# First mixture's routing and scatters moved into the units of the cross attention before it; output addition moved to the head of its unit

**Profile.** The page is one execution under the profiler, slowest core; times in us unless marked ns, Lnnn a source line. Parts: engine busy times, 40 slices in busy tenths (PEclk is TensorE's granted clock), DMA queues, the critical chain, the costliest instruction groups (busy, mean ns, idle before and its releaser), DMA issues.

```text
span 3749.5 us, 82277 instructions
## 1 busy us (share of the span) xinstructions
PE 3068.5 (82%) x24738; PEld 2411.8 (64%) x24738; DVE 2509.9 (67%) x7115; ACT 1949.8 (52%) x5709; POOL 1467.7 (39%) x1584
## 2 busy tenths in 40 slices
PE   4999799999999998439919999899975654999980
PEld 3666688888888887327707777566653332777760
DVE  6777677666667675447776777799965566444448
ACT  3555577777777776213354444455543321444448
POOL 2222211111111110766604444466646665555550
PEclk9999899999999998559959999899977776999995
DMA  7000000000000001123230000000011112222227
GB/s 191 13 11 11 10 6 6 6 6 6 5 6 6 5 3 40 53 70 88 85 92 1 0 0 0 24 23 22 23 55 47 47 48 72 76 76 78 77 78 213
DMA packets 185214, 157.34 MB, mean 42 GB/s; under 512 B 42480, under 2 KB 160704, under 8 KB 184768
## 3 DMA queue, kind: packets, MB, share of 16 engines
q1 hardware_dynamic: 159552, 101.32, 9.9%
q0 software_dynamic: 25344, 52.15, 4.2%
HBM read 89.58 MB, written 63.79 MB: 41 GB/s over the span
## 4 chain that ended last, share of the span: by engine, by line
PE 69%; DVE 15%; issue 6%; POOL 4%; DMA 2%; ACT 2%; SPq 2%; DVEq 1%; ACTq 0%; POOLq 0%
PE PS L1516 7%; PE PS L1535 7%; PE PS L636 6%; PE PS L605 6%; POOL moe_slots L1435 4%; PE PS L614 3%; PE PS L203 3%; PE PS L227 2%; PE PS L1526 2%; PE PS L928 2%; PE PS L213 2%; PE PS L941 2%; PE PS L178 2%; PE PS L1507 2%; PE PS L917 2%
## 5 line engine op out<-in xcount | busy, mean ns | idle before, releaser
L1610 POOL DMA_INDIRECT moe_results<-moe_Y,moe_target x408 | 393.0, 963 | 314.2 <-ACT moe_Y L1602 206.0
L1435 POOL DMA_INDIRECT moe_slots<-moe_rows,moe_where x384 | 374.6, 976 | 203.5 <-issue 114.0
L738 DVE TENSOR_REDUCE cross_top<-PS 128x4 f32<-128x512 f32 x256 | 176.8, 691 | 285.5 <-PE PS L605 284.5
L682 ACT ACTIVATE cross_E<-PS,cross_neg_top 128x128 f32<-128x128 f32 x1024 | 360.4, 370 | 1.4 <-DVE cross_neg_top L744 1.4
L1516 PE MATMUL PS<-moe_expert_w,moe_xT 128*128 x816 | 317.3, 471 | 0.0
L636 PE MATMUL PS<-cross_B,cross_CT 128*128 128x128 f32 x2048 | 274.2, 277 | 50.7 <-DVE X L766 50.7
L1535 PE MATMUL PS<-moe_expert_w,moe_HT 128*128 (+1 forms) x1632 | 312.0, 298 | 0.2
L636 PEld LDWEIGHTS PS<-cross_B,cross_CT 128*128 128x128 f32 x2048 | 260.5, 191 | 78.9 <-issue 63.2
L295 ACT ACTIVATE l_E<-l_E 128x512 f32<-128x512 f32 x256 | 161.6, 631 | 233.9 <-DVE l_E L358 232.2
L1139 POOL TENSOR_TENSOR linear_Q_own<-linear_Q,own 128x256 f32<-128x256 f32 x256 | 163.6, 668 | 303.2 <-ACT linear_K L1012 218.1
L605 PE MATMUL PS<-cross_KVT,cross_QA 128*128 128x128 f32 x2048 | 270.7, 275 | 1.9 <-ACT cross_E L682 1.2
(11 more groups left out here) (317 smaller groups left out, 8273.2 us busy)
## 6 DMA issues: line engine op xcount, KB each, us to landing
moe_XS<-moe_slots SPq DMA_DIRECT2D x408, 64.5 KB
moe_YL<-moe_results SPq DMA_DIRECT2D x64, 256.0 KB, 2.9
moe_YL<-moe_results SPq DMA_DIRECT2D x64, 128.0 KB, 2.0
moe_results<-moe_Y,moe_target POOLq DMA_INDIRECT x408
moe_slots<-moe_rows,moe_where POOLq DMA_INDIRECT x384, 2.3
craw<-in_ctx SPq DMA_DIRECT2D x32, 128.0 KB, 2.7
cross_C<-in_ctx SPq DMA_DIRECT2D x64, 64.0 KB, 2.2
l_cn<-in_ctx SPq DMA_DIRECT2D x16, 256.0 KB, 2.7
```

What stands on the lines that cost most here:

```text
L682: act.activation(E[:, u % E_RING, part], PS[:, S_BANK + u % 2, part], ACT.Exp, scale=SCALE, bias=neg_top[:, u % 2, p:p + 1], accum_out=tot ...
L738: dve.tensor_reduce(out=top[:, u % 2, :], in_=by_head(PS[:, S_BANK + u % 2, :]), axis=AX.X, op=ALU.max)\
L1435: pool.indirect_dma_start(out=rows_dram[:, :], out_offset=bass.IndirectOffsetOnAxis(ap=where[:, g % ROWS_RING, j, k:k + 1], axis=0), in_=r ...
L1610: pool.indirect_dma_start(out=y_dram[:, :], out_offset=bass.IndirectOffsetOnAxis(ap=target[:, x % Y_RING:x % Y_RING + 1], axis=0), in_=Y[: ...
```

**Starting point.**

- median of 3 runs: 3759.49 us (3757.08 to 3764.1)
- profiled execution: 3751.25 us; span 3749.5 us
- PE busy: 3068.5 us (82%)
- DVE busy: 2509.9 us (67%)
- ACT busy: 1949.8 us (52%)
- POOL busy: 1467.7 us (39%)

**Reference program.**

```python
def _L0_xattn_ref(x, latents, ...):
    x = layer_norm(x, ln_m_g, ln_m_b); lat = layer_norm(latents, ln_l_g, ln_l_b)
    q = lat @ Wq
    k, v = jnp.split(jnp.concatenate([x, lat], axis=1) @ Wkv, 2, axis=-1)   # 16 heads of 64
    attn = jax.nn.softmax(jnp.einsum('bhid,bhjd->bhij', q, k) * 64 ** -0.5, axis=-1)
    out = jnp.einsum('bhij,bhjd->bhid', attn, v)
    return merge_heads(out) @ Wout

def _L0_ffn_ref(x, router_w, router_b, w1, b1, w2, b2):                      # E = 8, K = 2
    probs = softmax(x @ router_w + router_b); top-2 experts of each token, weights normalised
    rank of each (token, expert) in the order of tokens; those past the capacity get no weight
    y = sum over the two experts of weight * (gelu(x @ w1[e] + b1[e]) @ w2[e] + b2[e])
```

**Patch.** The first mixture's routing is no longer a stage of its own. It is cut into nine batches (seven of 8 tiles, two of 4), and each batch is spread over units of the cross attention, from the unit after its last tile was added: layer norm scales by a VectorE chain of 22 links (no ScalarE), rows by GpSimd, transposes, logits and ranks by TensorE in the bank of the preparation steps, the picking chain in portions of 4 to 11 links per unit, scatters one in a unit, four in eight units (two in a unit after unit 256). The units' loops run on until the last scatter. The addition of a tile to x goes from the end of VectorE's unit to its head. The rows ring has two buffers in place of three. The second mixture keeps its own stage. The attention rows are still normalised by VectorE. Core of the diff:

```diff
@@ -517,7 +517,7 @@
     return s
 
 
-def cross_attention(st, w, ctx_dram):
+def cross_attention(st, w, ctx_dram, routing):
...
@@ -638,21 +638,28 @@
         if quarter == 3:
             mm.then_inc(out_ready, 1)
 
+    LAST = max(UNITS + OUT, routing.last_unit + 1)
+
     def pe(eng, start=None, start_count=0):
         eng.wait_ge(start, start_count)
         for q in range(NSTEP):
             prep_pe(eng, 0, q)
         eng.wait_ge(prep_copied, NSTEP)
-        for u in range(UNITS + OUT):
+        done = NSTEP
+        for u in range(LAST):
             if exists(u):
                 scores_pe(eng, u)
             if exists(u - TURN):
                 transpose_pe(eng, u - TURN)
             for half in range(2):
                 for sp, q in steps(u, half):
+                    if half == 0:
+                        routing.bank_read_pe(eng, u - 1)
                     prep_pe(eng, sp, q)
+                    done += 1
                 if half == 0 and exists(u - VALUES):
                     values_pe(eng, u - VALUES)
+            routing.unit_pe(eng, u, PREP_BANK, prep_copied, done)
             if exists(u - OUT):
                 out_pe(eng, u - OUT)
 
@@ -693,7 +700,7 @@
     def act(eng):
         for q in range(NSTEP):
             prep_act(eng, 0, q)
-        for u in range(UNITS + VALUES):
+        for u in range(LAST):
             if exists(u - TURN):
                 pT_act(eng, u - TURN)
             for half in range(2):
@@ -703,12 +710,14 @@
                     exp_act(eng, u)
             if exists(u - VALUES):
                 o_act(eng, u - VALUES)
+            routing.unit_act(eng, u)
 
     def norm(eng, sp, t, kinds):
 
         n = 2 * sp + t
         if t == 0 and kinds[0] == 0:
             after(eng, kv_ready, sp)
+            after(eng, lat_split, 2 * sp)
             eng.wait_ge(c_loaded[sp % 2], 32 * (sp // 2 + 1))
         for kind in kinds:
             src, scale, shift = ((st.X[:, n, :], st.scale, st.shift), (C[:, sp % 2, t, :], st.c_scale, st.c_shift))[kind]
@@ -725,11 +734,6 @@
     def by_batch(v):
         return v.rearrange("p (t b q) -> p t b q", b=2, q=64)
 
-    def norm_of(eng, u):
-        sp, x = u // 8 + 2, u % 8
-        if exists(u) and 1 <= x <= 4 and sp < SUPERS4:
-            norm(eng, sp, (x - 1) // 2, ((x - 1) % 2,))
-
     def by_head(v):
         return v.rearrange("p (h k) -> p h k", h=4)
 
@@ -768,11 +772,19 @@
         dve.wait_ge(x_done, n + 1)
         dve.bn_stats(st.stats[:, n, :], st.X[:, n, :]).then_inc(stats_done, 1)
 
+    def norm_of(eng, u):
+        sp, x = u // 8 + 2, u % 8
+        if exists(u) and 1 <= x <= 4 and sp < SUPERS4:
+            norm(eng, sp, (x - 1) // 2, ((x - 1) % 2,))
+
     def dve(eng):
         for sp in range(2):
             for t in range(2):
                 norm(eng, sp, t, (0, 1))
-        for u in range(UNITS - 4 + ADD + 1):
+        routing.start_dve(eng)
+        for u in range(LAST):
+            if (u - ADD) % 4 == 0 and exists(u - ADD):
+                x_dve(eng, u - ADD)
             if exists(u):
                 top_dve(eng, u)
             if exists(u):
@@ -783,9 +795,9 @@
             if exists(u - TURN):
                 split_dve(eng, u - TURN)
             norm_of(eng, u)
-            if (u - ADD) % 4 == 0 and exists(u - ADD):
-                x_dve(eng, u - ADD)
+            routing.unit_dve(eng, u, stats_done, PREP_BANK)
         eng.wait_ge(stats_done, TILES)
+        eng.wait_ge(normed, 8 * SUPERS4)
 
     def pool(eng):
         gain, bias = (v[:, :, :].unsqueeze(1).to_broadcast([128, 2, 2, 128]) for v in (w.gain, w.bias))
@@ -797,6 +809,8 @@
             after(eng, prep_mm, NSTEP * (sp - 2) + 1)
             eng.wait_ge(scaled, sp + 1)
             eng.tensor_tensor(out=kv, in0=rows, in1=bias, op=ALU.add).then_inc(kv_ready, 1)
+
+        def split(sp):
             high, low = KV_high[:, sp % SPLIT_RING, :, :].bitcast(R), KV_low[:, sp % SPLIT_RING, :, :].bitcast(R)
             after(eng, o_ready, 8 * (sp - SPLIT_RING + 1))
             eng.wait_ge(kv_ready, sp + 1)
@@ -814,13 +828,22 @@
             eng.tensor_tensor(out=by_batch(low).bitcast(R), in0=lat_of(sp), in1=by_batch(high), op=ALU.subtract)\
                .then_inc(lat_split, 1)
 
-        affine(0)
-        latents(0)
-        affine(1)
-        for sp in range(1, SUPERS4):
-            latents(sp)
-            if sp + 1 < SUPERS4:
-                affine(sp + 1)
+        for sp in range(2):
+            affine(sp)
+            split(sp)
+            if sp == 0:
+                latents(0)
+        routing.start_pool(eng)
+        for u in range(LAST):
+            sp, x = divmod(u, 8)
+            if x == 1 and sp + 1 < SUPERS4:
+                latents(sp + 1)
+            if sp + 2 < SUPERS4:
+                if x == 5:
+                    affine(sp + 2)
+                if x == 6:
+                    split(sp + 2)
+            routing.unit_pool(eng, u)
...
-def routed_experts(st, tag, w, experts, picks, hidden, gated, scales_count, capacity=None, out_dram=None):
+def routed_experts(st, tag, w, experts, picks, hidden, gated, scales_count, batches, capacity=None, out_dram=None,
+                   route_mem=None, own_mem=None):
 
     nc, sem = st.nc, lambda name: st.sem(f"{tag}_{name}")
     s = Engines()
     E, K = experts, picks
     TB = 8
-    BATCHES = TILES // TB
+    BATCHES = len(batches)
+
+    beside = route_mem is not None
     REGION = TOKENS + 128
     SPARE = E * REGION
     NB = TOKENS * K // 128 + E
@@ -1165,36 +1191,52 @@
     SHARED = 3
     WIDTH = 2 * hidden if gated else hidden
     STRIDE = w.stride
-    XS_RING, Y_RING, YL_RING, H_RING, FLIGHT, BODY, ROWS_RING, NTH = 8, 8, 4, 4, 4, 8, 3, 34
+    XS_RING, Y_RING, YL_RING, H_RING, FLIGHT, BODY, NTH = 8, 8, 4, 4, 4, 8, 34
+    ROWS_RING, XNT_RING = (2, 1) if beside else (3, 2)
...
+    def rows_pool(pool, g, x):
+        if x == 0:
+            after(pool, scattered[g % ROWS_RING], scattered_until(g))
+            pool.wait_ge(normed, NORM_LINKS * (g + 1))
+        for j in range(4 * x, 4 * x + 4):
+            n = batches[g][0] + j
+            pool.tensor_scalar(rows[:, g % ROWS_RING, j, :, 0:DIM], st.X[:, n, :].unsqueeze(1).to_broadcast([128, K, DIM]),
+                               scale[:, n:n + 1], shift[:, n:n + 1], ALU.mult, ALU.add).then_inc(rows_ready, 1)
+
...
+    def turned_dve(dve, g, x, bank):
+        dve.wait_ge(xT_ready, batches[g][0] // 4 + x + 1)
+        after(dve, logits_ready, g - XNT_RING + 1)
+        dve.tensor_copy(XNT[:, g % XNT_RING, x, :], PS[:, bank, :]).then_inc(xT_copied, 1)
...
+    def batch_dve(dve, g, bank):
+
+        done, first, T = [0], batches[g][0], batches[g][1]
+        PAUSES = (3, 9, 15, PICKS_MADE, PICKS_MADE + 7, PICKS_MADE + 11)
 
         def link(ins):
             done[0] += 1
             ins.then_inc(picked, 1)
             dve.wait_ge(picked, LINKS * g + done[0])
+            if beside and done[0] in PAUSES:
+                yield
 
...
+        yield from link(dve.tensor_tensor(out=slot_, in0=rank, in1=region_of[:, :].unsqueeze(1).to_broadcast([128, T, E]),
                                op=ALU.add))
         for k in range(K):
+            for value, out in ((slot_, where_f[:, 0:T, k]), (route_, weight[:, first:first + T, k])):
+                yield from link(dve.tensor_tensor(out=product_, in0=hits[:, k, 0:T, :], in1=value, op=ALU.mult))
+                yield from link(dve.tensor_reduce(out=out, in_=product_, axis=AX.X, op=ALU.add))
+        after(dve, scattered[g % ROWS_RING], scattered_until(g))
+        dve.tensor_copy(rows[:, g % ROWS_RING, 0:T, :, DIM].bitcast(INT32), ids[:, first:first + T, :]).then_inc(placed, 1)
+        dve.tensor_copy(where[:, g % ROWS_RING, 0:T, :], where_f[:, 0:T, :]).then_inc(placed, 1)
+        yield from link(dve.tensor_reduce(out=batch_sum[:, :], in_=chosen_.rearrange("p t e -> p e t"), axis=AX.X, op=ALU.add))
+        yield from link(dve.tensor_tensor(out=before_batch[:, :].bitcast(R), in0=before_batch[:, :], in1=batch_sum[:, :], op=ALU.add))
+
+    def scatter_pool(pool, g, j, k):
+        if j == 0 and k == 0:
+            pool.wait_ge(placed, 2 * g + 2)
+            pool.wait_ge(rows_ready, batches[g][0] + batches[g][1])
+        pool.indirect_dma_start(
+            out=rows_dram[:, :], out_offset=bass.IndirectOffsetOnAxis(ap=where[:, g % ROWS_RING, j, k:k + 1], axis=0),
+            in_=rows[:, g % ROWS_RING, j, k, :], in_offset=None).then_inc(scattered[g % ROWS_RING], 16)
+
+
+
+    NORM_LINKS = 6 + 3 + 12 + 1
+
+    def norm_dve(dve, g):
+        first, T = batches[g]
+        done = [0]
+
+        def link(ins):
+            done[0] += 1
+            ins.then_inc(normed, 1)
+            dve.wait_ge(normed, NORM_LINKS * g + done[0])
+            if done[0] % 6 == 0:
+                yield
+        stats = st.stats[:, first:first + T, :]
+        me, mo = stats[:, :, 1], stats[:, :, 4]
```

(237 more changed lines are left out.)

141 lines of the change are left out of this document (78 added, 63 removed).

**After the run.** The edit saved 3.5% of the run time.

The changed kernel took 3630.32 us (median, 3629.61 to 3632.73) against 3760.46 us before (median of four runs): ratio 0.9654, 95% interval 0.9640 to 0.9669, 130 us less. The profiled execution's span went from 3749.5 to 3627.9 us, 121.6 us less; the profiled execution of the kernel before was the shortest of its runs here, so the medians say a little more than the traces.

The account below looks back on a forecast made before the run. TensorE was taken to bound the cross attention, and a serial stretch of 190 us, mostly scatters, to lie between the layers: 3759 - 140 - 50 + 35 + 30 = about 3635 us, range 3595 to 3690.

Parts of the forecast that it names:

- The serial stretch: Last projection to first expert block's rows: 190 us, mostly 128 scatters, removed except a 50 us tail; gain 140 us.
- a tail of 50 us: After the last projection: links 16 us, rows to ranks 8, eight scatters or tables and pads 20, two DMAs 5.
- The norm links: In the tail of the last batches: about 22, with 43 picking links, at 0.25 us each, 16 us together.
- The addition at the head: Cross attention units: frees most of TensorE's wait for x, 0.2 us in 256 units, gain 50 us.
- The price inside the units: Cross attention units with routing: 35 us of added TensorE work plus 30 us of stalls on TensorE's path.
- 35 of TensorE's work: Inside the units: logits, some 15 us at full clock, plus transposes and ranks, together 35 us.
- 30 of stalls: On TensorE's path: VectorE portions of 1.5 us or more against 1.1 us slack, plus shared bank waits, 30 us.
- The way to the slower side: Routing units: VectorE bound, slowed by GpSimd, 0.9 us lost in each of 250 units, 225 us; slower given 0.04.

Follow-up runs that it names:

- the chain spread: Changed kernel with the picking chain of the first five batches in portions of 2 to 4 links over twelve units, not 4 to 11 over seven: 3611.73 us.

**Why the prediction was right.**

The forecast was about 3635 us; measured 3630.3 us. (A unit is one batch element with eight heads of the cross attention; a batch is the routing of eight tiles; a link is one small operation of a chain in which each waits for the one before.) The main cause of the gain is that the serial routing between the cross attention and the expert blocks no longer stands by itself: from the last projection to the first block's start there were 188.8 us before and there are 43.0 us after. With the routing moved alone, and the addition to x left at the end of its unit, the kernel took 3683.8 us against 3762.3 us. The second part is the addition at the head of the unit, which alone gave 3694.6 us against 3762.3 us.

Term by term:

- **The serial stretch, forecast to shrink from 190 to a tail of 50 us: right.** By the same marks (rows of the first block landed) it is 47.3 us. What the tail consists of was right in the main. From the last projection 8.1 us go to the rest of the batch before, its scatters, and the wait until GpSimd comes to the last rows; 6.3 us to rows, transposes and logits; 9.1 us to the last picking chain; 23.8 us to counts, tables, pads and loads. The norm links, which the forecast counted, hide beside the scatters of the batch before, which it did not. The scatters of the last batch hide beside the tables, where scatters were the bound before: 128 of them, nearly all on the chain.
- **The addition at the head, forecast at 50 us: right in kind, a little small.** Alone it brought the end of the cross attention forward by 60.4 us: 2.0 us for each eight units, where the visible wait was 0.2 us a unit. With the routing in place it is worth 55.7 us there (1551.1 against 1495.4 us), since eight units with routing work get back only 1.1 us (norm links) or 1.3 us (picking) of it; with picking, VectorE is the bound there.
- **The price inside the units, forecast at 65 us (35 of TensorE's work, 30 of stalls): right in kind, too small by 15.** With the addition at the head in both kernels, the routing makes the cross attention 80.1 us longer (1415.3 to 1495.4 us). Each full batch of eight tiles costs 10.7 us: eight units with norm links and transposes take 34.2 us and eight with logits and picking 36.3 us, where eight free ones take 29.9 us; 4.6 us more came from half clock in two batches.
- **What that price consists of: the two terms were near, and two things were missing.** TensorE's busy and idle time inside the stage tell them apart, first with the addition moved alone, then in the changed kernel (stretch, us, busy time and number of PE, PEld, DVE, ACT, POOL, granted clock, DMA share, GB/s):

```profile
484.20:1415.30 931.10, 930.62 (x7334) 877.25 (x7332) 690.62 (x1602) 775.78 (x2757) 172.06 (x176) 1.00 0.02 5
```

```profile
483.40:1495.40 1012.00, 978.42 (x7584) 909.11 (x7582) 811.17 (x2101) 774.66 (x2764) 320.24 (x348) 0.99 0.04 12
```

  TensorE's added matmuls measure 1.7 us of logits, 1.2 of transposes and 1.1 of ranks a batch at full clock, near 4.0 us, or 30 us for the 60 tiles that are routed inside the stage; 35 were forecast. Its idle time grew from 0.5 to 33.6 us, 20.1 us of it waits for VectorE's probabilities; 30 were forecast as stalls. Not in the sum were the 4.6 us at half clock, and some 13 us of busy time that no added matmul accounts for. The profile models the ends of matmuls, so these may be waits too; that is not shown.
- **Whose price it is.** When transposes and logits were issued twice, 2.9 us more a batch, the cross attention grew by 16.3 us of some 21 us of added matmuls, so TensorE's own work shows for the most part. VectorE's portions of six or seven links on top of a unit that already holds 2.2 to 3.4 us of VectorE's work make four units in a row last 19.7 us, where the same four take 14.5 us with the addition moved alone. When the picking of five batches was cut finer, without less work, the kernel took 3611.7 us, 19 us under the changed one.
- **The way to the slower side, VectorE as the bound and GpSimd in its way, exists, but in few units.** Of 32 units 16 run at the free pace of 29.9 us for eight, though scatters lie in them too. The loss is 80 us, not the 225 us that would have been needed.

That the sum came out within 5 us owes something to chance: the price inside the units was 15 us too low, while the addition gave 6 to 10 us and the tail 3 us more than forecast, and the stages behind the change took 4.5 us more in the profiled execution of the changed kernel (2089.5 against 2085.0 us). Why is open; between 2085.0 and 2090.5 us lie those stages in all six kernels, and runs of the kernel before differ by more than that (3752 to 3772 us in one set). So an error of 5 us is as small as these measurements can tell.

**What to carry to other kernels.**

A serial stage of small dependent operations can be moved into a stage that another engine bounds, for the price of the units in which it makes its own engine the bound: count that engine's busy time unit by unit and not over the stage (VectorE was 80% busy on average here, but 18.4 of 19.7 us in four units of 32). Cut such a chain so that each portion fits in the slack of one unit; the same links in portions of about three instead of six gave back 16 us, 4.6 us of it because the granted clock no longer fell. And put an operation that another engine waits for into the idle time ahead of a wait that its engine has in any case: moving one addition from the tail to the head of its unit was worth 60 us in the traces (68 us of 3762 by the medians).

**What the runs showed of the hardware.**

VectorE's operations stretch while GpSimd computes on SBUF. The same links of the changed kernel that take 0.23 us elsewhere took 0.94 and 1.18 us when GpSimd's tensor operations ran; first VectorE's timeline, then GpSimd's (start, us, engine, line):

```profile
917.52 0.94 DVE L1442 TENSOR_TENSOR moe_hits<-prio,moe_best 128x64 f32<-128x64 f32 x1
918.50 0.20 DVE L1446 CAST moe_chosen<-moe_hits 128x64 fp32r<-128x64 f32 x1
918.73 1.18 DVE L1447 SCALAR_TENSOR_TENSOR moe_left<-moe_hits,moe_left 128x64 f32<-128x64 f32 x1
...
920.92 1.02 DVE L748 TENSOR_SCALAR cross_neg_top<-cross_top 128x4 f32<-128x4 f32 x1
```

```profile
917.06 1.32 POOL L808 TENSOR_TENSOR cross_rows_now<-cross_rows_now,cross_gain 128x512 f32<-128x512 f32 x1 [11.46 <-DVE cross_rows_now L727]
918.53 1.30 POOL L811 TENSOR_TENSOR cross_KV<-cross_rows_now,cross_bias 128x512 f32<-128x512 f32 x1
919.96 0.61 POOL L817 CAST cross_KV_high<-cross_KV 128x512 fp32r<-128x512 f32 x1
920.64 1.26 POOL L819 TENSOR_TENSOR cross_KV_low<-cross_KV,cross_KV_high 128x512 fp32r<-128x512 f32 x1
```

Each long operation ends just behind one of GpSimd's (start plus duration: 918.46 and 918.38, 919.91 and 919.83, 921.94 and 921.90 us), which looks like waiting rather than sharing. Summed over the cross attention, VectorE's operations that overran the median of their own shape by over 0.15 us did so by 51 us in all in the changed kernel, 32 us before. Of the 51 us 25 lie in 30 of the 256 large multiplications that form the probabilities (L758), which overran by 29 us before as well; new are 10 us on the links and 12 us on the negated row maximum. The Trainium skill, "SBUF — State Buffer", section "SBUF: two separate sides", states that a VectorE operation with two SBUF inputs and a GpSimd operation that reads SBUF take a shared port pair by an exclusive lock, held for a whole instruction. This trace agrees for the first two of the long operations, which have two inputs each, with the ends above beside it; the third has one input, and this case is not in that statement. No run took GpSimd's operations away, so what they cost the kernel is not shown.

The granted clock fell in a few places of the stage that the change filled, most times close to a wait of TensorE. In two of the seven full batches of the changed kernel it fell to half for 6.8 us, and the group of eight took 38.6 in place of 36.3 us. TensorE had just waited 2.4 us for VectorE; the eight passes of the scores 6 us later took 1.71 us, where 1.06 us is usual:

```profile
1053.20 0.66 PE L614 MATMUL PS<-ident,cross_E 128*128 128x128 f32 x4 [2.40 <-DVE cross_E L758]
...
1059.54 1.71 PE L605 MATMUL PS<-cross_KVT,cross_QA 128*128 128x128 f32 x8
...
1064.79 1.06 PE L605 MATMUL PS<-cross_KVT,cross_QA 128*128 128x128 f32 x8
```

The other batches had the same wait and kept full clock; why is open. With transposes and logits issued twice the clock fell seven times for 3.4 us, six of them during this wait (at 931.7 us, with a wait of 2.41 us that ended at 931.9), at 0.5 us each. With the routing in the units and the addition left at the end it fell four times, near waits of 3.5 us for the addition. In the kernel before, with the addition moved alone, and with the chain spread, it never fell between 470 and 1400 us.
